# Queries and keys with time in the partition rows, projected in four quarters of the array

**Profiler page.** One profiled execution on the slowest core, in us unless ns is written; L12 is line 12 of the kernel. 1 busy time (PEld: TensorE's weight loads), 2 busy tenths in 40 slices (PEclk: granted clock), 3 DMA queues, 4 the chain that ended last, 5 costly groups with the idle time before them and its releaser, 6 DMA issues.

```text
span 126.0 us, 2986 instructions
## 1 busy us (share of the span) xinstructions
PE 117.5 (93%) x999; PEld 59.7 (47%) x999; DVE 80.0 (63%) x192; ACT 61.4 (49%) x127; POOL 50.6 (40%) x97
## 2 busy tenths in 40 slices
PE   5798799999999999999999999999998899879992
PEld 2264699894452323333233323232326653667771
DVE  0007344546558469999997898688788876642232
ACT  4103623931795766477355725755483075322240
POOL 7707626998557656578777701100110000000000
PEclk9999999999999999999999999999999999999999
DMA  4999999999500125766656665544300000000001
GB/s 113 344 381 440 440 259 226 244 276 328 235 3 0 42 95 198 197 221 202 207 182 207 201 204 183 163 142 165 120 0 0 0 0 5 0 0 5 0 5 42
DMA packets 8546, 19.14 MB, mean 152 GB/s; under 512 B 2512, under 2 KB 2960, under 8 KB 8147
## 3 DMA queue, kind: packets, MB, share of 16 engines
q1 hardware_dynamic: 8368, 18.90, 46.8%
q10 hardware_dynamic: 163, 0.06, 0.2%
HBM read 18.69 MB, written 0.26 MB: 150 GB/s over the span
## 4 chain that ended last, share of the span: by engine, by line
PE 74%; DVE 15%; DMA 4%; ACT 3%; issue 2%; ACTq 0%; DVEq 0%
PE banks L916 22%; PE banks L930 21%; PE banks L1057 6%; PE banks L819 6%; DMA wide<-in_early 4%; DVE wide L722 3%; PE banks L970 2%; PE banks L790 2%; PE banks L864 2%; PE banks L881 2%; PE banks L1037 1%; DVE stats L581 1%; DVE mean_var L584 1%; DVE wide L685 1%; DVE centred L586 1%
## 5 line engine op out<-in xcount | busy, mean ns | idle before, releaser
L510 ACT ACTIVATE hb<-banks,late 128x512 f32<-128x512 f32 x60 | 36.8, 687 | 22.7 <-PE banks L916 22.1
L916 PE MATMUL banks<-x_two,w_two 64*128 64x512 f32 x128 | 32.1, 616 | 0.3
L930 PE MATMUL banks<-hb,w2e 128*64 128x512 f32 x128 | 30.3, 603 | 0.0
L685 DVE SCALAR_TENSOR_TENSOR wide<-banks,b_t,room 128x512 f32<-128x512 f32 x31 | 23.1, 746 | 4.3 <-PE banks L930 4.2
L691 DVE TENSOR_TENSOR half<-half,wide 128x512 f32<-128x512 f32 x29 | 20.4, 705 | 1.0
L916 PEld LDWEIGHTS banks<-x_two,w_two 64*128 64x128 f32 x128 | 11.0, 185 | 19.5 <-issue 11.9
L930 PEld LDWEIGHTS banks<-hb,w2e 128*64 128x64 f32 x128 | 7.9, 136 | 20.8 <-ACT hb L510 10.8
L443 POOL COPY w_two<-w_experts 128x256 f32 x16 | 7.5, 474 | 21.4 <-PE banks L916 19.3
L443 POOL COPY w_own<-w_experts 128x256 f32 x27 | 11.7, 434 | 7.6 <-issue 6.4
L431 POOL TENSOR_TENSOR w_experts<-w_experts,ws_t 128x256 f32<-128x256 f32 x16 | 11.0, 734 | 3.4 <-DMA w_experts<-in_wr_t 3.4
L762 PE MATMUL banks<-zeros 128*128 128x512 bf16 x32 | 9.7, 427 | 1.3 <-POOL zeros L405 1.3
(11 more groups left out here) (186 smaller groups left out, 158.2 us busy)
## 6 DMA issues: line engine op xcount, KB each, us to landing
room<-gates_dram SPq DMA_DIRECT2D x64, 128.0 KB, 3.1
w_experts<-in_wr_t SPq DMA_DIRECT2D x1, 2048.0 KB, 15.3
w_two<-in_w SPq DMA_DIRECT2D x8, 256.0 KB, 10.5
w2e<-in_w2e SPq DMA_DIRECT2D x1, 2048.0 KB, 15.7
wide<-in_patches SPq DMA_DIRECT2D x3, 512.0 KB, 5.8
w_qkvg<-in_qkvg SPq DMA_DIRECT2D x1, 1024.0 KB, 8.9
late<-in_late SPq DMA_DIRECT2D x1, 620.5 KB, 9.8
wo_rows<-in_wo_diag SPq DMA_DIRECT2D x4, 64.0 KB, 14.2
```

The lines of the kernel that those rows point to most:

```text
L510: A(hb[:, s % HELD, :], bank[Z_BANKS[s % QUAD]][:, :], ACT.Relu, bias=b1_t[:, expert_of(s):expert_of(s) + 1]).then_inc(h_relu, 1)
L685: V.scalar_tensor_tensor(prod[:, i % 2, :], bank[Y_BANKS[i % QUAD]][:, :], b2_t[:, i:i + 1], gates_sb[:, u, :], ALU.add, ALU.mult).then_in ...
L916: last = mm(bank[Z_BANKS[(2 * i + r) % QUAD]][:, :], w1_two[rows, i, :], x2_two[rows, :], start=True, stop=True)
L930: last = mm(bank[Y_BANKS[i % QUAD]][k * D:(k + 1) * D, :], w2e[:, k * E // 2 + i, :], hb[:, (2 * i + k) % HELD, :], start=True, stop=True)
```

**Old kernel.**

| what | value |
|---|---|
| time, median of 3 | 127.98 us (127.64 to 130.53) |
| the profiled execution: its time, its span | 128.16 us, 126.0 us |
| TensorE (PE) matmuls busy | 117.5 us, 93% of the span |
| VectorE (DVE) busy | 80.0 us, 63% |
| ScalarE (ACT) busy | 61.4 us, 49% |
| GpSimd (POOL) busy | 50.6 us, 40% |
| granted TensorE clock | 9 of 9 tenths in all 40 slices |
| chain that ended last, by engine | PE 74%, DVE 15%, DMA 4%, ACT 3% |
| chain, line 819 (`project`) | 6% of the span |

**Reference program.**

```python
mn = (m - mu) * rsqrt(var + EPS) * gamma + beta          # m: (8, 64, 64)
q = (mn @ Wq).reshape(N, L, H, C)                        # H = 8 heads, C = 32 channels
k = (mn @ Wk).reshape(N, L, H, C)
v = (mn @ Wv).reshape(N, L, H, C)
g = sigmoid(mn @ Wg + bg).reshape(N, L, H, C)
att = softmax(einsum('slhc,tlhc->sth', q, k) * scale, axis=1)
o = einsum('sth,tlhc->slhc', att, v) * g
return o.reshape(N, L, H * C) @ Wo + bo
```

**Patch.** Queries and keys are projected by a new function, `queries_and_keys`. For each image it takes the 64 times as the stationary operand (64 rows of channels by 64 times, every eighth column) and the weights of queries and keys together as the moving one (2 x 8 heads x 16 channels = 256 columns), so that time comes to lie in the output rows. Even images work in the upper 64 rows of the array and odd ones in the lower 64; the first 16 channels of each head go to the upper 64 output rows and the other 16 to the lower. For that the normalized tokens are written twice, stacked, as in the next layer's (`turn_twice`), and `mn_two` holds all 512 tokens in both halves of the rows. `project`, still used for values and gate, becomes 32 products of 64 rows by 32 columns in place of 16 of 128 rows by 64 columns. Queries and keys are copied in eight copies of 128x256 in place of four of 128x512, into (channel, image, head). The scores and values now run over (image, head) in place of (head, image); `off_head` is computed on VectorE from the identity.

```diff
-        q4 = room[:, 0 * N:2 * N].rearrange("p (l h b) -> p l h b", l=TJ, h=HEADS)
-        k4 = room[:, 2 * N:4 * N].rearrange("p (l h b) -> p l h b", l=TJ, h=HEADS)
-        v4 = room[:, 4 * N:6 * N].rearrange("p (l h b) -> p l h b", l=TJ, h=HEADS)
+        mn_two = wide[:, 5 * N:6 * N]
+        qk = room[:, 0:4 * N].rearrange("p (m c b h) -> p m c b h", b=B, m=2, h=HEADS)
+        v4 = room[:, 4 * N:6 * N].rearrange("p (l b h) -> p l b h", l=TJ, h=HEADS)
...
-            A(mn_t[:, 0, :], bank[X1_BANKS[0]][:, 0:P], ACT.Identity, bias=beta, scale=gamma).then_inc(mn_a, 1)
-
-            for m, dst in enumerate((q4, k4, v4)):
+            A(mn_two[:, HALVES[0]], bank[X1_BANKS[0]][:, HALVES[0]], ACT.Identity, bias=beta, scale=gamma).then_inc(mn_a, 1)
+
+            for m in range(2):
                 act.wait_ge(proj_made, 1 + 2 * m)
-                A(dst[:, :, 0:4, :].rearrange("p l h b -> p h l b"),
-                  bank[QKV_BANKS[2 * m]][:, :].rearrange("p (h l b) -> p h l b", h=4, b=B), ACT.Copy).then_inc(proj_act, 1)
+                for i in range(2):
+                    A(qk[:, i, :, 4 * m:4 * m + 3:2, :].rearrange("p c b h -> p b h c"),
+                      bank[QKV_BANKS[2 * m]][:, :].rearrange("p (b m h c) -> p m b h c", b=2, m=2, h=HEADS)[:, i], ACT.Copy).then_inc(proj_act, 1)
+            act.wait_ge(proj_made, 5)
+            A(v4[:, :, :, 0:4].rearrange("p l b h -> p h l b"),
+              bank[QKV_BANKS[4]][:, :].rearrange("p (h l b) -> p h l b", h=4, b=B), ACT.Copy).then_inc(proj_act, 1)
...
-                    if n == 1:
+                    if n <= 1:
                         V.tensor_tensor(xn_two[:, js, :, :], centred[:, js, :].unsqueeze(2).to_broadcast([P, 2, 2, D]),
...
+            kept(V.tensor_reduce(sm[:, 0:HEADS], ident[0:D, 0:D].rearrange("p (b h) -> p h b", b=B), AX.X, ALU.add))
+            kept(V.tensor_scalar(off_head.rearrange("p (b h) -> p b h", b=B), sm[:, 0:HEADS].unsqueeze(1).to_broadcast([D, B, HEADS]), -1.0, 1e30, ALU.add, ALU.mult))
...
-            V.tensor_scalar(mn_t[:, 1, :], bank[X1_BANKS[1]][:, 0:P], gamma, beta, ALU.mult, ALU.add).then_inc(mn_dve, 1)
+            V.tensor_scalar(mn_two[:, HALVES[1]], bank[X1_BANKS[1]][:, HALVES[0]], gamma, beta, ALU.mult, ALU.add).then_inc(mn_dve, 1)
...
-            for q in range(2):
-                pe.wait_ge(x_norm, q + 1)
-                nc.tensor.transpose(bank[X1_BANKS[q]][:, 0:P], xn[:, 2 * q:2 * q + 2, :].rearrange("p r d -> p (r d)"),
-                                    ident).then_inc(x1_turned, 1)
+            turn_twice(0, X1_BANKS, x1_turned)
+
+            def queries_and_keys(bs):
+
+                for b in bs:
+                    rows, at = slice(b % 2 * D, (b % 2 + 1) * D), b // 2 % 2 * 2 * P
+                    of_b = mn_two[rows, :].rearrange("p (t b) -> p t b", b=B)[:, :, b]
+                    for r in range(2):
+                        first = b % 2 * HC + r * HC // 2
+                        last = mm(bank[QKV_BANKS[b // 4 * 2 + b % 2]][r * D:(r + 1) * D, at:at + 2 * P], of_b,
+                                  w_qkvg[rows, 0:2, :, first:first + HC // 2], start=True, stop=True)
+                    if b % 4 >= 2:
+                        last.then_inc(proj_made, 1)
 
             def project(m, banks_of):
 
                 for h in range(HEADS):
-                    for q in range(2):
-                        moved = mn_t[:, q, :] if m != 2 else mn_t[:, q, :].rearrange("p (r k b) -> p k r b", r=2, b=B)
-                        last = mm(bank[banks_of[h // 4]][q * D:(q + 1) * D, (h % 4) * P:(h % 4 + 1) * P],
-                                  w_qkvg[:, m, h, :], moved, start=True, stop=True)
+                    for j in range(J):
+                        rows = slice(j % 2 * D, (j % 2 + 1) * D)
+                        moved = mn_two[rows, j * P:(j + 1) * P]
+                        if m == 2:
+                            moved = moved.rearrange("p (r k b) -> p k r b", r=2, b=B)
+                        last = mm(bank[banks_of[h // 4]][j * HC:(j + 1) * HC, (h % 4) * P:(h % 4 + 1) * P],
+                                  w_qkvg[rows, m, h, j % 2 * HC:(j % 2 + 1) * HC], moved, start=True, stop=True)
...
-            project(0, QKV_BANKS[0:2])
+            queries_and_keys(range(0, 4))
             pe.wait_ge(h_kept, 1)
-            project(1, QKV_BANKS[2:4])
+            queries_and_keys(range(4, 8))
             project(2, QKV_BANKS[4:6])
```

More of the change, by code:

```diff
@@ L605, in _ @@
             dve.wait_ge(x1_turned, 2)
-            V.tensor_scalar(mn_t[:, 1, :], bank[X1_BANKS[1]][:, 0:P], gamma, beta, ALU.mult, ALU.add).then_inc(mn_dve, 1)
-            for m, dst in enumerate((q4, k4, v4)):
+            V.tensor_scalar(mn_two[:, HALVES[1]], bank[X1_BANKS[1]][:, HALVES[0]], gamma, beta, ALU.mult, ALU.add).then_inc(mn_dve, 1)
+            for m in range(2):
                 dve.wait_ge(proj_made, 2 + 2 * m)
-                V.tensor_copy(dst[:, :, 4:8, :].rearrange("p l h b -> p h l b"),
-                              bank[QKV_BANKS[2 * m + 1]][:, :].rearrange("p (h l b) -> p h l b", h=4, b=B)).then_inc(proj_dve, 1)
+                for i in range(2):
+                    V.tensor_copy(qk[:, i, :, 4 * m + 1:4 * m + 4:2, :].rearrange("p c b h -> p b h c"),
+                                  bank[QKV_BANKS[2 * m + 1]][:, :].rearrange("p (b m h c) -> p m b h c", b=2, m=2, h=HEADS)[:, i]).then_inc(proj_dve, 1)
+            dve.wait_ge(proj_made, 6)
+            V.tensor_copy(v4[:, :, :, 4:8].rearrange("p l b h -> p h l b"),
+                          bank[QKV_BANKS[5]][:, :].rearrange("p (h l b) -> p h l b", h=4, b=B)).then_inc(proj_dve, 1)
             dve.wait_ge(score_made, 1)
@@ L808, in _, with turn_twice @@
             keep_warm(WARM["norm_0"])
-            for q in range(2):
-                pe.wait_ge(x_norm, q + 1)
-                nc.tensor.transpose(bank[X1_BANKS[q]][:, 0:P], xn[:, 2 * q:2 * q + 2, :].rearrange("p r d -> p (r d)"),
-                                    ident).then_inc(x1_turned, 1)
+            def turn_twice(n, banks_of, made):
+                for j in range(J):
+                    if j % 2 == 0:
+                        pe.wait_ge(x_norm, 2 * n + j // 2 + 1)
+                    last = nc.tensor.transpose(bank[banks_of[j // 2]][:, j % 2 * P:(j % 2 + 1) * P], xn_two[:, j, :, :].rearrange("p r d -> p (r d)"), ident)
+                    if j % 2 == 1:
+                        last.then_inc(made, 1)
@@ L827, in _ @@
             pe.wait_ge(mn_dve, 1)
-            project(0, QKV_BANKS[0:2])
+            queries_and_keys(range(0, 4))
             pe.wait_ge(h_kept, 1)
-            project(1, QKV_BANKS[2:4])
+            queries_and_keys(range(4, 8))
             project(2, QKV_BANKS[4:6])
-            pe.wait_ge(proj_act, 2)
-            pe.wait_ge(proj_dve, 2)
+            pe.wait_ge(proj_act, 4)
+            pe.wait_ge(proj_dve, 4)
             for l in range(TJ):
                 r = l % 2
-                last = mm(bank[ATT_BANK][r * D:(r + 1) * D, 0:D], q4[:, l, :, :].rearrange("p h b -> p (h b)"),
-                          k4[:, l, :, :].rearrange("p h b -> p (h b)"), start=(l < 2), stop=(l >= TJ - 2))
+                last = mm(bank[ATT_BANK][r * D:(r + 1) * D, 0:D], qk[:, 0, l, :, :].rearrange("p b h -> p (b h)"),
+                          qk[:, 1, l, :, :].rearrange("p b h -> p (b h)"), start=(l < 2), stop=(l >= TJ - 2))
             last.then_inc(score_made, 1)
-            pe.wait_ge(proj_act, 3)
-            pe.wait_ge(proj_dve, 3)
+            pe.wait_ge(proj_act, 5)
+            pe.wait_ge(proj_dve, 5)
             for c in range(2):
@@ L846, in _ @@
                     last = nc.tensor.transpose(bank[VT_BANKS[c]][:, k * P:(k + 1) * P],
-                                               v4[:, at:at + 2, :, :].rearrange("p r h b -> p (r h b)"), ident)
+                                               v4[:, at:at + 2, :, :].rearrange("p r b h -> p (r b h)"), ident)
                 last.then_inc(vt_made, 1)
@@ L863, in _ @@
                         dst = bank[O_BANKS[2 * c + r]][:, 0:4 * D].rearrange("p (h l b) -> p h l b", h=HEADS, b=B)[:, :, k, :]
-                        last = mm(dst, vt[r * D:(r + 1) * D, 4 * c + k, :], att_t[r * D:(r + 1) * D, :].rearrange("p (h b) -> p h b", b=B),
+                        last = mm(dst, vt[r * D:(r + 1) * D, 4 * c + k, :], att_t[r * D:(r + 1) * D, :].rearrange("p (b h) -> p h b", b=B),
                                   start=True, stop=True)
@@ L889, in _ @@
             keep_warm(WARM["norm_1"], 1)
[L890 to L895, removed]
+            turn_twice(1, X2_BANKS, x2_turned)
             pe.wait_ge(dma_w1[0], 32)
```

**Forecast.** The prediction took TensorE to set the pace from the projections to the end. Its terms, 1.9 us less with 0.2 and 0.3 more, gave 1.4 us gained, to 126.6 us, range 125.5 to 128.3.

**After the run.** Run time went up by 3.9%.

The changed kernel took 133.62 us (median; 132.58 to 137.82), the kernel before 129.25 us on the same chips (127.64 to 132.71). The ratio is 1.0387, 95% interval 1.0342 to 1.0431: 3.9% slower, some 5 us. The ratio compares fast executions alone, while the medians include the slower ones that both kernels had. The profiled execution took 132.81 us, with a span of 130.9 us against 126.0.

What follows compares the result with a forecast made beforehand.

Steps and rivals of the forecast that it cites:

- Behind this, TensorE holds the chain to the end, so the gain carries through: After the projections: TensorE sets the pace to the kernel's end, so the whole 1.4 us gain reaches the total time.
- four quarters overlap as two halves do: Query and key projections: four 64x64 array quarters work at once, a record of 256 columns taking about 60 ns.
- The outcome feared on the other side: Projections: quarters overlap only two at a time, 3.8 us more, about 132 us; slower by over 2% had chance 0.08.
- queries and keys cost 1.9 us less: Query and key projections on TensorE: 32 records in 1.9 us in place of 64 in 3.8 us.
- the prediction's own row of 86 records in 4.69 us: Profile row cited for TensorE's projection line, the chain of waits from 14.2 us to the softmax, before the scores.
- values and gate cost 0.2 us more: Value and gate projections: 64 records each at 32 ns, 2.0 us against 1.9, so 0.2 us more for both.
- writing and turning the tokens twice costs 0.3 us ahead of the projections: Before the projections: doubled VectorE writes, two more transposes and a larger copy, partly hidden behind ScalarE's table load, add 0.3 us.
- the copies of queries and keys end before the scores: Copies after the projections, 0.42 us each at 128x256, run beside the values' projection and finish before the scores.

**Why the prediction was wrong.**

The changed kernel was forecast to gain 1.4 us, to 126.6 us, and lost about 5: it took 133.6 us, 1.0387 of the time of the kernel before.

The step that failed is "Behind this, TensorE holds the chain to the end, so the gain carries through", which put what the change does to the stages behind the scores at nothing. Main cause: TensorE ran out of instructions twice, 1.21 us inside the gate's products and 1.99 us inside the output projection, which the change doesn't touch, and behind the second stretch its granted clock fell to half for 3.4 us, while the stretch from the output projection to the experts took 1.06 us longer. TensorE's instructions arrive in packets of 16 KB, 256 in each, and both stretches lie at borders 256 instructions apart. The changed stream has more and shorter products ahead of the output projection (66 instructions more). It passed the 256 instructions ahead of the first stretch in 4.9 us and those ahead of the second in 6.3, where the kernel before took 6.9 and 9.1, while the loads of weights for later stages kept the DMA engines busy (share 1.05 from 21.4 to 25.4 us), and the packet with the instructions behind the second border started 6.0 us after TensorE had gone past the first. With 3.5 MB of these loads held back until 25 us and TensorE's program left as it was, that packet started 1.4 us after the first border (DMA share 0.06), the 1.99 us and the fall of the clock were gone, 0.48 us of the first stretch stayed, and the ratio to before was 0.9989 (0.9878 to 1.0100). Holding the same loads back in the kernel before changed nothing that could be measured (0.9961, 0.9870 to 1.0052). Over all kernels that were run, this packet started within 1.4 us of the first border in the three with the loads held back, and 3.9 to 6.4 us after it in the five without. So the loss is shown to come from instructions that arrive late beside the loads. The price of the clock alone is read from one stretch of the trace (4.83 us against 3.77), not isolated by a run.

Point by point, for the rest:

- That four quarters overlap as two halves do: right. 32 records of 256 columns took 2.02 us (1.9 forecast). The outcome feared on the other side, quarters that overlap only two at a time, did not happen; that it was priced at 132 us, near the result, is chance.
- That queries and keys cost 1.9 us less: too large. In the kernel before the 96 records of queries, keys and values ran at 54.8 ns each (5.26 us from the first to the scores), not at the gate's 59 ns, as the prediction's own row of 86 records in 4.69 us says too. So both cost 3.51 us before and 1.96 after (first product to the values), and the saving is about 1.55 us.
- That values and gate cost 0.2 us more: it was 0.4. From their first product to the scores the values took 1.88 us, against 1.75 (a third of 5.26); the gate, without its idling, took 2.17 against 1.90.
- That writing and turning the tokens twice costs 0.3 us ahead of the projections: it was 0.48.
- That the copies of queries and keys end before the scores: so they did, on ScalarE and VectorE at 18.4 us, with the scores at 19.1. The copies of the values were left out of the sum. They write floats 32 bytes apart and took 1.10 us on VectorE in place of 0.69, and the turning of the values waited for them: from the start of the scores to it 1.38 us in place of 1.07. The Trainium skill, "SBUF — State Buffer", section "Door 1: The DMA port swizzle", has lines of 16 bytes and a penalty for each access that goes to a new one; by the direction of 0.69 to 1.10 us the trace agrees.

From the first copy of the embedding to the first expert product the kernel before took 23.01 us. The changed kernel with the loads held back took 23.21, and less its idling of 0.48 us 22.73: 0.3 us gained. With the new queries and keys, but the values and gate of before, it is 22.44 us, 0.6 us gained, with no idle stretch in that execution. So even undisturbed the change was worth about a fifth of the 1.4 us by these traces, and its queries and keys alone two fifths; the timed executions are too far apart to show either.

What stays open: how the loads delay a packet. The lag is not fixed: in two executions with the same stream up to there the packet started 6.4 and 3.9 us after the first border (at 29.37 and at 26.54 us). Nor is it the loads alone: in the changed kernel the next packet started 7.1 us after the second border (32.18 to 39.32 us), though the DMA share was 0.12 and less from 34.2 us on. Two attempts to bring the stall about in the kernel before, with 64 added instructions on zeros ahead of the gate or ahead of the output projection, showed none: each time the packet had landed in time.

**What to carry to other kernels.**

Splitting products into more, shorter ones is paid for in instructions too. Where TensorE passes 256 instructions in less time than the next ones take to come (here 6.4 and 8.6 us from one border until TensorE could pass the next, while loads for later stages filled the DMA engines), look for idle stretches inside a run of equal products that nothing releases, and for the packets of the instruction queue. Then hold back loads that aren't needed yet, or keep the instruction count down; and look past the lines that a change touches, since the stretch can fall behind them and the clock with it.

**What the runs showed that was not expected.**

- A border that costs 1.99 us in one kernel costs nothing in another, 66 instructions away: the kernel before crosses it in the layer norm at 32.02 us, 1.45 us after its packet landed.
- In the kernel before with 32 added products of 8 columns ahead of the output projection, the clock fell to half for 6.8 us (29.2 to 36.0 us) with no idle stretch ahead of it, in the output projection's 64 records of 64 columns; with loads held back too it fell at 29.55 us for 3.4. Without the 32 it was full in all slices.
- Writes of single floats 32 bytes apart cost VectorE 1.10 us for 512 columns, against 0.69 in runs of eight; 256 bytes apart, as queries and keys are written, four copies of 256 columns took 1.96 us, 0.49 each in the mean, against 0.42 for one that writes them side by side.
